# Fetching the node places of two groups of sums in one register load of VectorE

**Profiler page.** The page is one execution under the profiler, slowest core; times in us unless marked ns, Lnnn a source line. Parts: engine busy times, 40 slices in busy tenths (PEclk is TensorE's granted clock), DMA queues, the critical chain, the costliest instruction groups (busy, mean ns, idle before and its releaser), DMA issues. The chain is left out here.

```text
span 6152.0 us, 102772 instructions
## 1 busy us (share of the span) xinstructions
PE 4578.2 (74%) x26822; PEld 3641.5 (59%) x26823; DVE 3281.2 (53%) x7421; ACT 2718.4 (44%) x7490; POOL 3579.4 (58%) x3847
## 2 busy tenths in 40 slices
PE   5746666664499975888888887353469999999999
PEld 3434444443244444878887786242258888888888
DVE  7658888865666675222222222625735555555554
ACT  6623111110388842323232322252347777777776
POOL 3357777773377754777777776152255555555551
PEclk9967888876699998888888887555579999999999
DMA  3269999987266633222222224155943333333332
GB/s 115 78 201 309 302 300 303 311 281 172 84 192 194 192 111 117 59 59 56 59 56 59 56 58 49 43 155 158 275 110 111 111 111 111 114 108 111 106 110 41
DMA packets 540968, 853.11 MB, mean 139 GB/s; under 512 B 107316, under 2 KB 404422, under 8 KB 540537
## 3 DMA queue, kind: packets, MB, share of 16 engines
q0 software_dynamic: 155200, 394.25, 24.7%
q1 hardware_dynamic: 378264, 428.97, 22.0%
q10 hardware_dynamic: 7200, 26.22, 1.4%
HBM read 623.02 MB, written 232.53 MB: 139 GB/s over the span
## 5 line engine op out<-in xcount | busy, mean ns | idle before, releaser
L732 POOL DMA_INDIRECT es_got<-TAB,es_idx x1088 | 1064.5, 978 | 370.3 <-issue 314.3
L2712 POOL DMA_INDIRECT sx_got<-XN,sx_idx x833 | 804.3, 966 | 384.6 <-issue 362.3
L846 POOL DMA_INDIRECT es_got<-KV,es_idx x832 | 813.3, 978 | 273.7 <-issue 241.2
L2875 ACT ACTIVATE sx_hT<-sx_HP,se_bias,se_scale 128x128 f32<-128x128 f32 x1568 | 627.3, 453 | 435.9 <-PE sx_HP L2968 407.0
L927 PE MATMUL es_QP<-Q,es_OLT 128*128 x1664 | 559.4, 494 | 173.9 <-ACT es_OLT L886 173.9
L2766 DVE TENSOR_TENSOR sx_AGG<-sx_AGG,sx_SUMS 128x256 f32 x833 | 350.6, 421 | 499.0 <-issue 90.9
L1091 DVE COPY feats<-es_got 128x64 f32 (+1 forms) x272 | 54.3, 200 | 1047.0 <-DMA es_got<-TAB,es_idx 964.9
L1273 PE MATMUL ev_SP<-ev_W,ev_OL 128*128 128x264 f32 x1664 | 528.3, 438 | 56.3 <-DVE AGG L1256 23.7
L927 PEld LDWEIGHTS es_QP<-Q,es_OLT 128*128 128x128 f32 x1664 | 387.5, 244 | 296.8 <-issue 232.2
L1122 PE MATMUL es_HP<-es_xT,fe_w 128*128 128x128 f32 x3200 | 506.7, 324 | 19.7 <-DMA es_xT<-XT 19.7
L886 ACT ACTIVATE es_OLT<-es_OT 128x512 f32<-128x512 f32 x209 | 124.8, 597 | 850.5 <-PE es_OT L913 850.5
(11 more groups left out here) (432 smaller groups left out, 9146.2 us busy)
## 6 DMA issues: line engine op xcount, KB each, us to landing
VE<-es_got SPq DMA_DIRECT2D x208, 512.0 KB, 5.3
ev_got<-VE SPq DMA_DIRECT2D x208, 512.0 KB
HOT<-es_OL SPq DMA_DIRECT2D x272, 128.0 KB, 2.0
ev_OL<-HOT SPq DMA_DIRECT2D x68, 512.0 KB, 3.8
YE<-es_y SPq DMA_DIRECT2D x200, 128.0 KB
cb_y<-YE ACTq DMA_DIRECT2D x50, 512.0 KB, 5.3
es_got<-TAB,es_idx POOLq DMA_INDIRECT x1088, 2.4
sx_got<-XN,sx_idx POOLq DMA_INDIRECT x833, 3.1
```

Source lines behind the costliest of these rows:

```text
L732: nc.gpsimd.indirect_dma_start(got[:, slot, k, :], None, table, bass.IndirectOffsetOnAxis(ap=idx[:, slot, k:k + 1].bitcast(u32), axis=0)). ...
L846: nc.gpsimd.indirect_dma_start(got[:, slot, k, :], None, table, bass.IndirectOffsetOnAxis(ap=idx[:, slot, k:k + 1].bitcast(u32), axis=0)). ...
L2712: nc.gpsimd.indirect_dma_start(got[:, j, :], None, table, bass.IndirectOffsetOnAxis(ap=idx[:, parity, j:j + 1].bitcast(u32), axis=0)).then ...
L2875: last = s_.activation(hT[l][:, slot, j, :], HP[l][:, j * P:(j + 1) * P], ACT.Relu, bias=se.bias[l][:, e, j:j + 1], scale=se.scale[l][:, e ...
```

**Old kernel.**

| | before |
|---|---|
| median of three runs | 6169.17 us (6167.70 to 6210.46) |
| the profiled execution, its own time | 6153.78 us |
| its span in the profile | 6152.0 us |
| TensorE matmul, busy over the span | 4578.2 us (74%) |
| VectorE, busy over the span | 3281.2 us (53%) |
| ScalarE, busy over the span | 2718.4 us (44%) |
| GpSimd, busy over the span | 3579.4 us (58%) |
| 5000 to 5200 us: TensorE / VectorE / ScalarE / GpSimd busy | 186.33 / 107.28 / 144.73 / 109.76 us |
| 5000 to 5200 us: granted TensorE clock | 0.99 |

**Computes.**

```python
# h = layernorm(x)
agg = segment_sum(h[src], dst)                 # the sums of this study
z = (1.0 + eps) * h + agg
z = relu(z @ W1 + b1) @ W2 + b2
x = x + relu(layernorm(z + h) * gamma + beta)

# x_n = layernorm(x), w = softmax(mean(x_n) @ Wr + br): 8 experts of three products each
h = relu(bn(einsum('bfd,edh->bfeh', x_n, W1) + b1))
h = relu(bn(einsum('bfeh,ehk->bfek', h, W2) + b2))
y = einsum('bfeh,ehd->bfed', h, Wo) + bo
return x + einsum('bfed,fe->bfd', y, w)
```

**Patch.** Before, each group fetched its own places right ahead of its adds: nine loads a tile, of one or two registers. After, every even group fetches its own places and those of the next group: five loads a tile, of 3, 4, 4, 4 and 2 registers. The places wait in a list until their add.

```diff
+            fetched_ahead = []
+
+            def places(q, v, tag):
+                count = SIZE[v] + (SIZE[v + 1] if v + 1 < GROUPS else 0)
+                regs = [dve.alloc_register(f"sx_pos_{tag}_{v}_{k}") for k in range(count)]
+                dve.load(regs, pos[0:1, chunk(q, v):chunk(q, v) + count])
+                fetched_ahead.extend(dve.snap(reg, donate=True, min_val=0, max_val=DUMP) for reg in regs)
+
             def adds(q, parity, v, tag):
-                at = bass.ds(chunk(q, v), SIZE[v]) if not isinstance(q, int) else slice(chunk(q, v), chunk(q, v) + SIZE[v])
-                regs = [dve.alloc_register(f"sx_pos_{tag}_{v}_{k}") for k in range(SIZE[v])]
-                dve.load(regs, pos[0:1, at])
-                for k, reg in enumerate(regs):
-                    tile = dve.snap(reg, donate=True, min_val=0, max_val=DUMP)
+                if v % 2 == 0:
+                    places(q, v, tag)
+                for k in range(SIZE[v]):
+                    tile = fetched_ahead.pop(0)
                     m = chunk(q, v) + k
                     if k == 0:
                         dve.wait_ge(collected, m + SIZE[v])
```

**Forecast.** TensorE was taken to bound the last program. Over 46 tiles, 1.5 us each gives 69 us and the whole 2.44 us wait 112; 80 us was taken from 6169.17, giving 6089 us, between 6060 and 6145.

**Effect.** New time over old: 0.9885, so faster.

| | before | after |
|---|---|---|
| median | 6168.43 us (6163.19 to 6210.46, 6 runs) | 6119.18 us (6093.12 to 6139.52, 6 runs) |
| ratio to before | | 0.9885, 95% interval 0.9850 to 0.9921 |
| the profiled execution, its own time | 6153.78 us | 6093.12 us |
| its span in the profile | 6152.0 us | 6091.3 us |
| the last program, from the transfer of the tile order to the end of the span | 6152.0 - 4415.66 = 1736.3 us | 6091.3 - 4433.16 = 1658.1 us |

The median fell by 49 us (0.8%); the ratio in the table, which is not simply that of the two medians, puts the gain at 1.15% (0.8 to 1.5%). The last program alone became faster by 78 us in the two profiled executions. What lies before it is the same code in both, and there the profiled execution of after lost 17.5 us (4433.16 against 4415.66).

What follows compares the result with a forecast made beforehand.

Steps and rivals of the forecast that it cites:

- What bounds the tile: Last program: TensorE sets the pace; a tile takes 33.2 us, one took 31.7 us, so about 1.5 us is avoidable.
- The place: Group 1's register load lies in VectorE's 2.77 us gap, TensorE waiting 2.44 us; other removed loads are off the bottleneck.
- The price of the longer loads: Loads ahead of the removed ones grow by about 0.4 us, at about 0.2 us a register.
- Slower, had the long load moved to group 0: The 2.1 us load reaches TensorE whole in each tile, in place of 1.5 us: 6197 us; slower by over 1%: 0.05.
- a matter of that moment: If group 1's long load depends on when it is issued, removing it there makes the long load disappear.
- The other case that it named: The long load moves to group 2, whose sums have slack on TensorE.
- The sum and the total: 46 tiles: 69 us at 1.5 us each, 112 us at 2.44 us; 80 us (1.3%) taken, giving 6089 us.
- The step that missed: The whole kernel's time was forecast by taking 80 us from 6169.17 us, giving 6089 us.

**Why the prediction was right, and where a step missed.**

**The cause of the measured gain.** In the last program before, VectorE reads in each tile, with nine register loads, the node tiles to which nine groups of sums are added. One of these loads, that of group 1, mostly began 0.5 to 0.8 us behind the issue of the larger store of finished output rows, and took about 2 us in place of 0.53 in 34 of 46 tiles. TensorE waited up to 2.4 us for the add behind it. With that one load removed the last program took 1656 us against 1736 us before and 1658 us with the whole change. With the other three removed and that one kept it took 1746 us. With no load removed and the store of 106 rows issued about 3 us later it took 1672 us, and no load took more than 0.55 us. So 64 of the 78 us are the end of the collision between that load and the store, and the other 14 us are the group's own short load leaving TensorE's path.

**What bounds the tile.** The prediction read TensorE as the pace and 1.5 us a tile as avoidable, from one tile of 31.7 us against a mean of 33.2 us. Right, and slightly small: a tile took 31.3 us after. The mean over the 46 tiles with these adds fell from 33.11 to 31.34 us by the starts of their routing products (one set a tile), or 1.77 us a tile. The tile of 31.7 us had no long load but still had the short one, as the kernel with the later store shows, at 31.7 us a tile.

**The place.** The prediction took the load of group 1 for the one that counts and the other removed loads for worthless. Both held.

**The price of the longer loads.** It put about 0.2 us on each further register, so 0.4 us more for two places. The load of three registers took 0.74 to 0.77 us and that of four mostly 0.96 us (1.02 to 1.09 us for group 2), so this held. The longer load of group 0 did delay its add, but TensorE waited only 0.23 us for it in a tile of the trace after.

The Trainium skill, Runtime: NRT & Kernel Launch, section "Instruction fetch mechanics", puts the runtime's own register loads at about 200 ns a register even in bulk. The loads here, from SBUF, come near it: 0.31, 0.52, 0.74 and 0.96 us for one to four registers, or about 0.22 us for each further one, except for the loads of four told of below.

**Slower, had the long load moved to group 0.** It did not move there: the load of group 0 took 0.74 to 0.77 us in every tile, being over before the larger store. The prediction did not know what made the load long; it left open that it was a matter of that moment, and it was. The other case that it named, that the long load moves to group 2 and meets slack there, came true in five of 46 tiles: these loads took 1.25 to 2.47 us, and behind the longest TensorE waited 0.31 us.

**The sum and the total.** 80 us off the last program were predicted and 78 us measured. The 80 was chosen between 69 us, from the difference of the two tile times, and 112 us, the whole of one wait in every tile; no sum gave it, so how close it came is in part luck. The step that missed took these 80 us off the old median as if the rest stood still: 6089 us were named and 6119 us measured. The rest is not steady. In five profiled executions the identical programs ahead of the last one handed over at 4415.7 (before), 4416.8 (three other loads removed), 4433.2 (after), 4441.1 (one load removed) and 4458.7 us (store later). Nearly the same order shows in the granted clock of TensorE from 2200 to 2400 us. The rows are in that order; columns: the stretch, its us, busy us of PE, PEld, DVE, ACT and POOL, the granted clock, the DMA share, GB/s.

```profile
2200.00:2400.00 200.00, 126.83 (x670) 88.91 (x668) 151.12 (x631) 62.98 (x150) 92.89 (x250) 0.92 0.34 102
```

```profile
2200.00:2400.00 200.00, 129.82 (x676) 89.47 (x675) 153.10 (x633) 65.31 (x156) 95.60 (x252) 0.93 0.33 101
```

```profile
2200.00:2400.00 200.00, 139.22 (x639) 95.69 (x637) 145.37 (x598) 63.18 (x150) 90.93 (x240) 0.83 0.31 95
```

```profile
2200.00:2400.00 200.00, 157.45 (x552) 110.49 (x553) 126.51 (x534) 57.84 (x129) 80.76 (x219) 0.57 0.28 88
```

```profile
2200.00:2400.00 200.00, 162.24 (x520) 113.28 (x519) 120.66 (x506) 55.00 (x121) 75.86 (x205) 0.51 0.27 84
```

The lower that clock, the longer this stretch of untouched code. By the starts of the same SyncE issues, the instructions that ran from 2200 to 2400 us before took 0.2 us longer with three other loads removed, 11 us longer after, 38 us longer with one load removed and 52 with the store later. That is the largest single part of the differences in when the last program begins. So part of the 78 us is hidden by an earlier program's clock in the profiled run.

The other runs agree, by the mean granted clock that each has on record. Of 19 runs of the kernel before, 13 at 0.838 to 0.846 have a median of 6155 us and six at 0.823 to 0.829 one of 6209 us. Of the six runs after, two at 0.836 and 0.840 took 6095 and 6093 us, and four at 0.825 to 0.831 have a median of 6129 us. At about equal clock the change gained 61 and 80 us. The median of after is one of runs mostly at the lower mean clock, set against runs that were, by their times, mostly at the higher one.

Why the clock is lower in some executions stays open. Runs at 0.831 or less were four of six after and six of ten with only the load of group 1 removed, against six of 19 before, one of ten with the three other loads removed and one of five with the store later. So the change may have a part in it; this was not tried.

**Where the rest of a long wait went.** The wait itself was not all of its price. In the tile where TensorE stood still from 5515.66 to 5518.10 us before, the clock of the stretch behind it was

```profile
5518.10:5521.00 2.90, 2.90 (x15) 2.64 (x16) 1.72 (x5) 0.00 (x0) 0.76 (x1) 0.52 0.04 15
```

that is, 0.52, about the lower of its two levels (1.2 of 2.4 GHz), and a set of eight products took 1.92 us in place of 1.06. Tiles with a long load took mostly 33.1 us, and 34.7 to 35.1 us where this came on top, in ten of 46 tiles; after, no tile took over 32.0 us. From 4700 to 5700 us the mean clock was 0.99 before and 1.00 after. An estimate from these numbers: TensorE's waits for the adds (60.7 us from 4800 to 5700 us before, 23.5 after) fell from 2.23 to 0.82 us a tile, 65 us in 46 tiles, and ten times 1.6 us for the lower clock are 16 us, together 81 us, where 78 were measured. The prediction did not count this as a term of its own; it was inside the mean of 33.2 us.

**What to carry to other kernels.**

A register load that is long at one place of a loop and short at all others is worth placing against the transfers around it: compare long and short instances of the same load by the time since the last store was issued. The load can then be merged into an earlier load, or the store can be moved; here either brought most of the gain. Before a load is removed for its own time, look for the engine that waits behind it: with three of the four loads removed here, TensorE's waits stayed as they were (61.4 us in place of 60.7 from 4800 to 5700 us), and these three were worth nothing.

**What the runs showed of the hardware that was not expected.**

- A register load of VectorE that began 0.5 to 0.8 us behind the issue of a store of 106 rows of 1 KB from SBUF took about 1.5 us longer (2.0 in place of 0.53 us, and 2.47 in place of 0.96 us). The load of 2.47 us was over 3.0 us behind the issue, 1.0 us before the first packet of that store. Loads of four that began among moving packets, 2.3 to 2.5 us behind the issue, took mostly 1.02 to 1.09 us in place of 0.96. The gathers, 17 a tile, had no such effect: with the store moved, every load was short beside them. That the store's time decides was shown by moving it; what in the store holds the load was not tried.
- A load of four registers took 0.96 us in three tiles of four and 0.34 to 0.36 us in the fourth, where 17 places a tile put its first place at a multiple of four (0.36 to 0.62 us for group 2, which ran beside the store). So four aligned registers cost less than two, at 0.52 us. The two lines are the loads of after from 5389 to 5419 us and from 5420 to 5452 us, the first a tile with aligned loads of four, the second one without (its sixth load is the next tile's first):

```profile
L2758 DVEq TENSOR_LOAD <-sx_pos x5: 344/449/743, 5389.3 to 5416.5; - x5
...
L2758 DVEq TENSOR_LOAD <-sx_pos x6: 524/857/1033, 5420.6 to 5451.9; - x6
```

- A load of one register took 0.31 us. The Trainium skill, DMA: Bandwidth & Descriptors, section "Latency and other measured facts", gives a floor of about 600 ns for a register load; here the measurement decides, and it is half of that.
